# Decoder layer on 8 cores: first half of the q and k weights on ScalarE's queue, epsilon inside the statistics, orders laid anew

### What does this kernel compute?

```python
def _layernorm(x, axis=-1, eps=1e-05):
    m = jnp.mean(x, axis=axis, keepdims=True)
    v = jnp.var(x, axis=axis, keepdims=True)
    return (x - m) / jnp.sqrt(v + eps)

# x, ctx: (16, 256, 256); 16 heads of 16; hidden 768
# self attention, causal, scores / sqrt(256):
x = _layernorm(x + softmax(mask(q @ k.T / 16)) @ v @ w_o)
# cross attention over ctx, with biases, scores / 4:
x = _layernorm(x + softmax(q @ k.T / 4) @ v @ Wo.T + bo)
# gated feed-forward with integer weights times 1/127:
x = _layernorm(x + (silu(x @ wg.T) * (x @ wu.T)) @ wd.T)
```

### What does the change do?

`qk0` is asked for by ScalarE as its first instruction, and SyncE no longer asks for it, so `qk1` is SyncE's second transfer. The buffer of statistics has nine numbers for each tile instead of six: a third group with count 0, mean 0 and D * EPS as its sum of squares is written once at the start. bn_aggr over nine numbers then gives the variance with epsilon inside, and the separate addition of epsilon is gone (12 VectorE instructions of 128x1). GpSimd writes the constants of the cross values (`ones.cv`) before it makes the selection matrix. x of sequence 0 is rounded on ScalarE instead of VectorE, and the orders of all engines, with the banks of PSUM, are laid anew. The diff, cut to the beginning and parts of the tables and all of the code:

```diff
     "pe": """
-        project.s0.0@01 project2.s0.0 project.s0.1@23 project2.s0.1 stack.sq0.0@45 project.s1.0@67 stack.sk0.0@01
-        project2.s1.0 stack.sq0.1@45 scores.s0.0@23 stack.sk0.1@01 scores.s0.1@67 scores.s0.2@45 stack.sq1.0@23
+        project.s0.0@01 project2.s0.0 project.s0.1@23 project2.s0.1 project.s1.0@45 stack.sk0.0@67 stack.sq0.0@01
+        project2.s1.0 stack.sq0.1@23 scores.s0.0@67 stack.sk0.1@01 scores.s0.1@45 scores.s0.2@23 stack.sq1.0@67
...
     "act": """
-        round.sk0.0 round.sq1.0 project.s0.0.1 stack.sq0.1 round.sv.0 stack.sk0.0 project.s1.0 stack.sq0.2.3
+        round.x0.0 project.s0.0 round.sv.0 project.s0.1 stack.sk0.0 stack.sq0.0 project.s1.0 stack.sq0.2.3
...
     "dve": """
-        const.clear.0.1 round.x0.0 roundlo.x0.0 round.sq0.0 roundlo.sk0.0 round.sk1.0 roundlo.sq1.0 roundlo.sk1.0
-        round.x1.0 project.s0.0 roundlo.x1.0 const.copies.0 stack.sq0.0 project.s0.1 stack.sk0.1 project.s1.0
+        const.clear.0 roundlo.x0.0 round.sq0.0 round.sk0.0 roundlo.sk0.0 const.clear.1 round.sq1.0 round.sk1.0
+        roundlo.sk1.0 round.x1.0 roundlo.x1.0 project.s0.0 const.copies.0 project.s0.1 stack.sk0.1 stack.sq0.1
...
     "pool": """
-        const.select.0 ones.cv.0 roundlo.sq0.0 const.mask.0 round.ck.0 roundlo.sv.0 round.cq.0 round.cv.0 round.ctx1.0
-        roundlo.ctx1.0 roundlo.cq.0 exps.s0.0 ones.sv.0 exps.s0.1.2.3 round.ctx0.0 exps.s0.4.5.6.7 roundlo.ctx0.0
+        ones.cv.0 const.select.0 roundlo.sq0.0 roundlo.sq1.0 const.mask.0 ones.sv.0 roundlo.sv.0 round.ctx1.0
+        round.cv.0 roundlo.cv.0 exps.s0.0 roundlo.cq.0 exps.s0.1.2.3 roundlo.ctx0.0 exps.s0.4.5.6.7 roundlo.ctx1.0
...
-        bn = sb("bn", [P, QT, 6])
+
+        bn = sb("bn", [P, QT, 9])
...
-        spread = {name: sb("spread_" + name, [P, TT]) for name in ("x1", "x2", "y")}
...
-            for name in ("x0", "qk0", "qk1", "x1", "sv", "ck", "ctx0", "ctx1", "cv"):
+            for name in ("x0", "qk1", "x1", "sv", "ck", "ctx0", "ctx1", "cv"):
                 load(name)
...
         @block.scalar
         def _(act):
+            nc.scalar.dma_start(staged["qk0"], halves[0]).then_inc(arrived["qk0"], 16)
             for step in ORDERS["act"]:
...
                 if step == ("const", "clear", 1):
                     for t in (ident_between, causal, ident, one_row):
                         nc.vector.memset(t[:], 0.0)
+                    nc.vector.memset(bn[:, :, 6:8], 0.0)
+                    nc.vector.memset(bn[:, :, 8:9], D * EPS)
                     nc.vector.memset(half[:], -0.5).then_inc(sem["constants_dve"], 1)
...
-                    own(nc.vector.bn_stats(bn[:, n, :], rows[:, t, :]))
-                    own(nc.vector.bn_aggr(norms[which][:, t, :], bn[:, n, :]))
-                    nc.vector.tensor_scalar(spread[which][:, t:t + 1], norms[which][:, t, 1:2], EPS, None, ALU.add).then_inc(sem["spread"], 1)
+                    own(nc.vector.bn_stats(bn[:, n, 0:6], rows[:, t, :]))
+                    nc.vector.bn_aggr(norms[which][:, t, :], bn[:, n, :]).then_inc(sem["spread"], 1)
...
-                    nc.gpsimd.tensor_tensor(rstds[which][:, t:t + 1], spread[which][:, t:t + 1], half[:], ALU.pow).then_inc(sem["rstd"], 1)
+                    nc.gpsimd.tensor_tensor(rstds[which][:, t:t + 1], norms[which][:, t, 1:2], half[:], ALU.pow).then_inc(sem["rstd"], 1)
```

More of the change, by code:

```diff
@@ L51 @@
     "pe": """
-        project.s0.0@01 project2.s0.0 project.s0.1@23 project2.s0.1 stack.sq0.0@45 project.s1.0@67 stack.sk0.0@01
-        project2.s1.0 stack.sq0.1@45 scores.s0.0@23 stack.sk0.1@01 scores.s0.1@67 scores.s0.2@45 stack.sq1.0@23
-        scores.s0.3@01 project.s1.1@67 scores.s0.4@45 scores.s0.5@23 maxima.s0.0@01 project2.s1.1 stack.sk1.0@01
-        scores.s0.6@45 value.sv.0@23 scores.s0.7@67 exps.s0.0@01 value2.sv.0 scores.s1.0@45 maxima.s0.1@67
-        exps.s0.1@01 scores.s1.1@23 exps.s0.2@67 exps.s0.3@45 scores.s1.2@01 scores.s1.3@23 exps.s0.4@67 exps.s0.5@45
@@ L57 @@
[L57 to L76, removed]
@@ L77 @@
-        chunk.1.3@45 down.0.4 chunk2.1.3 chunk.1.4@01 down.0.5 chunk.1.5@67 chunk2.1.4.5 down.1.0@45 down.1.1.2.3.4.5
+        project.s0.0@01 project2.s0.0 project.s0.1@23 project2.s0.1 project.s1.0@45 stack.sk0.0@67 stack.sq0.0@01
+        project2.s1.0 stack.sq0.1@23 scores.s0.0@67 stack.sk0.1@01 scores.s0.1@45 scores.s0.2@23 stack.sq1.0@67
+        scores.s0.3@01 project.s1.1@45 scores.s0.4@23 scores.s0.5@67 maxima.s0.0@01 project2.s1.1 stack.sk1.0@01
+        scores.s0.6@23 value.sv.0@67 scores.s0.7@45 exps.s0.0@01 value2.sv.0 scores.s1.0@23 maxima.s0.1@45
@@ new lines @@
+        exps.s0.1@01 scores.s1.1@67 exps.s0.2@45 exps.s0.3@23 scores.s1.2@01 scores.s1.3@67 exps.s0.4@45 exps.s0.5@23
+        weigh.s0.0@0 weigh.s0.1 exps.s0.6@45 exps.s0.7@67 stack.sk1.1@12 stack.sq1.1@03 normalise.s0.0@45 weigh.s0.2@6
+        weigh.s0.3 scores.s1.4@01 maxima.s1.0@23 turn.s0.0@45 normalise.s0.1@67 scores.s1.5@23 output.s0.0@45
+        scores.s1.6@01 turn.s0.1@67 output.s0.1 scores.s1.7@23 output.s0.2 exps.s1.0@67 output.s0.3 exps.s1.1@01
+        value.sv.1@23 exps.s1.2@67 maxima.s1.1@45 exps.s1.3@01 value2.sv.1 project.ck0.0@67 transpose.x1.1@45
@@ new lines @@
+        transpose.x1.0@01 project2.ck0.0 exps.s1.4@23 project.cq0.0@45 exps.s1.5@01 project2.cq0.0 weigh.s1.0@2
+        weigh.s1.1 exps.s1.6@67 stack.ck0.0@34 stack.cq0.0@05 exps.s1.7@12 normalise.s1.0@67 weigh.s1.2@3
+        scores.c0.0@12 weigh.s1.3 scores.c0.1@45 turn.s1.0@67 normalise.s1.1@01 output.s1.0@23 scores.c0.2@67
+        scores.c0.3@45 turn.s1.1@01 output.s1.1.2 stack.ck0.1@01 output.s1.3 stack.cq0.1@45 project.ck1.0@67
+        maxima.c0.0@23 project2.ck1.0 scores.c0.4@01 value.cv.0@45 transpose.x1.2@23 transpose.x1.3@67 value2.cv.0
@@ new lines @@
+        exps.c0.0@01 scores.c0.5@67 project.cq1.0@23 exps.c0.1@45 scores.c0.6@01 project2.cq1.0 exps.c0.2@67
+        exps.c0.3@45 scores.c0.7@01 stack.cq1.0@23 stack.ck1.0@45 maxima.c0.1@01 stack.cq1.1@67 stack.ck1.1@23
+        scores.c1.0@45 scores.c1.1@01 weigh.c0.0@6 weigh.c0.1 scores.c1.2@23 exps.c0.4@01 scores.c1.3@45 exps.c0.5@67
+        exps.c0.6@23 normalise.c0.0@01 scores.c1.4@67 maxima.c1.0@45 exps.c0.7@01 scores.c1.5@23 scores.c1.6@45
+        weigh.c0.2@6 weigh.c0.3 scores.c1.7@01 turn.c0.0@45 exps.c1.0@23 normalise.c0.1@67 value.cv.1@45
@@ new lines @@
+        maxima.c1.1@01 exps.c1.1@23 value2.cv.1 output.c0.0@67 turn.c0.1@01 exps.c1.2@23 output.c0.1 exps.c1.3@45
+        output.c0.2 exps.c1.4@01 output.c0.3 exps.c1.5@23 weigh.c1.0@4 exps.c1.6@56 exps.c1.7@01 weigh.c1.1
+        weigh.c1.2@7 transpose.x2.0@23 transpose.x2.1@56 weigh.c1.3 normalise.c1.0@01 chunk.0.0@45 normalise.c1.1@23
+        chunk.0.1@67 turn.c1.0@01 chunk2.0.0 turn.c1.1@23 chunk2.0.1 output.c1.0@01 chunk.0.2@23 output.c1.1
+        chunk2.0.2 output.c1.2 chunk.0.3@67 output.c1.3 chunk.0.4@45 chunk2.0.3 chunk.0.5@23 chunk2.0.4.5 down.0.0@01
@@ L78 @@
+        down.0.1 transpose.x2.2@67 transpose.x2.3@45 down.0.2.3 chunk.1.0@67 down.0.4 chunk2.1.0 chunk.1.1@45 down.0.5
+        chunk.1.2@23 chunk2.1.1 chunk.1.3@67 chunk2.1.2 chunk.1.4@01 chunk2.1.3 chunk.1.5@45 chunk2.1.4.5 down.1.0@23
+        down.1.1.2.3.4.5
 """,
     "act": """
-        round.sk0.0 round.sq1.0 project.s0.0.1 stack.sq0.1 round.sv.0 stack.sk0.0 project.s1.0 stack.sq0.2.3
-        stack.sk0.3.2 stack.sq1.0.1 maxima.s0.0 project.s1.1 stack.sk1.0.1 exps.s0.0 value.sv.0 maxima.s0.1
@@ L82 @@
[L82 to L86, removed]
@@ L87 @@
-        unweigh.c1.1 transpose.x2.0.1 table.silu.0 gate.0.0 split.0.0 gate.0.1.2.3 split.0.1 gate.0.4 split.0.2
-        transpose.x2.3.2 split.0.3.4 gate.0.5 gate.1.0.1 split.0.5 gate.1.2 split.1.0 gate.1.3 split.1.2.1.3
-        gate.1.4.5 split.1.4.5
+        round.x0.0 project.s0.0 round.sv.0 project.s0.1 stack.sk0.0 stack.sq0.0 project.s1.0 stack.sq0.2.3
+        stack.sk0.2.3 stack.sq1.0.1 round.cq.0 maxima.s0.0 project.s1.1 stack.sk1.1.0 round.ctx0.0 exps.s0.0
+        value.sv.0 maxima.s0.1 exps.s0.1.2.3.4 round.ck.0 exps.s0.5.6.7 stack.sq1.2.3 unweigh.s0.1 maxima.s1.0
@@ new lines @@
+        turn.s0.0.1 exps.s1.0.1.2 maxima.s1.1 exps.s1.3 transpose.x1.1.0 raw.ck0.0 exps.s1.4 raw.ck0.1 project.cq0.0.1
+        exps.s1.5.6 stack.ck0.0 exps.s1.7 unweigh.s1.1 turn.s1.0.1 stack.ck0.3.2 stack.cq0.3.2 maxima.c0.0 raw.ck1.0.1
+        transpose.x1.3.2 value.cv.0 exps.c0.0.1 project.cq1.0.1 exps.c0.3.2 stack.cq1.1 stack.ck1.1 maxima.c0.1
+        stack.cq1.3 stack.ck1.2.3 unweigh.c0.0 exps.c0.4.5.6 maxima.c1.0 exps.c0.7 unweigh.c0.1 turn.c0.0 exps.c1.0
+        maxima.c1.1 exps.c1.1 value.cv.1 exps.c1.2.3.4.5.6.7 transpose.x2.0.1 unweigh.c1.1 table.silu.0 turn.c1.1
@@ L90 @@
+        gate.0.0.1.2 split.0.1.0.2 gate.0.3.4 split.0.3 gate.0.5 split.0.4 transpose.x2.2.3 split.0.5 gate.1.0
+        split.1.0 gate.1.1.2 split.1.1 gate.1.3 split.1.2 gate.1.4 split.1.3 gate.1.5 split.1.4.5
 """,
     "dve": """
```

(28 more changed lines are left out.)

### What does the profiler show before the change?

How to read it: one execution, slowest core, us unless ns; L and a number is a source line. 1 busy time by engine, 2 the same in 40 slices (tenths; PEclk the granted TensorE clock), 3 DMA queues, 4 the chain that set the end, 5 groups by cost and what they waited for, 6 DMA issues and landing times.

```text
span 113.0 us, 3386 instructions; the slowest of 8 cores (112.1 to 113.0 us)
## 1 busy us (share of the span) xinstructions
PE 100.7 (89%) x1419; PEld 82.3 (73%) x1419; DVE 88.2 (78%) x177; ACT 68.0 (60%) x124; POOL 47.4 (42%) x78
## 2 busy tenths in 40 slices
PE   6788999999999989989979898999999998999900
PEld 2267988987678977757968765687655997999800
DVE  4629799989998863899888999796486479648881
ACT  4112984797824867931879958749896455446300
POOL 2563429399810575880249600004060038006730
PEclk9999999999999999999999999999999999999995
DMA  2998970000000008008004400000000000000022
GB/s 73 182 294 286 293 256 16 9 3 6 0 3 9 0 3 273 17 0 268 17 3 131 154 3 0 6 3 3 6 0 0 6 0 0 0 6 0 3 93 93
DMA packets 3647, 7.10 MB, mean 63 GB/s; under 512 B 496, under 2 KB 1584, under 8 KB 3632
## 3 DMA queue, kind: packets, MB, share of 16 engines
q1 hardware_dynamic: 3200, 4.53, 13.2%
q0 software_dynamic: 432, 2.36, 6.4%
HBM read 6.29 MB, written 0.52 MB: 60 GB/s over the span
## 4 chain that ended last, share of the span: by engine, by line
PE 45%; DVE 30%; ACT 7%; DMA 5%; POOL 5%; issue 3%; SPq 1%; POOLq 1%; ACTq 0%
PE psum L509 17%; DVE neg_max L956 12%; DMA probs<-halves_dram 5%; ACT probs L847 4%; PE psum L683 4%; PE psum L747 3%; PE psum L606 3%; PE psum L663 3%; PE psum L518 3%; POOL stack_ck L1118 3%; PE psum L643 2%; DVE bn L1016 2%; PE psum L636 2%; PE psum L761 2%; PE psum L633 2%
## 5 line engine op out<-in xcount | busy, mean ns | idle before, releaser
L956 DVE TENSOR_REDUCE neg_max<-psum 128x6 f32<-128x768 f32 (+1 forms) x32 | 33.5, 1086 | 1.6 <-PE psum L627 1.1
L847 ACT ACTIVATE probs<-psum 128x768 f32<-128x768 f32 (+1 forms) x32 | 27.9, 920 | 4.6 <-PE psum L666 3.7
L1136 POOL TENSOR_SCALAR_AFFINE_SELECT probs<-probs 128x512 f32<-128x512 f32 x16 | 10.5, 670 | 9.3 <-ACT probs L847 9.1
L1118 POOL TENSOR_TENSOR stack_ck<-hidden,stack_q 128x256 fp32r<-128x256 f32 x7 | 5.1, 740 | 14.0 <-ACT stack_q L862 14.0
L509 PE MATMUL psum<-w_whole,o_turned 64*128 64x256 f32 x64 | 10.0, 395 | 0.2 <-DVE neg_max L956 0.2
L1114 POOL TENSOR_TENSOR rstd_x<-spread_x,half 128x1 f32<-128x1 f32 x8 | 4.8, 604 | 11.4 <-DVE spread_x L1018 11.4
L858 ACT ACTIVATE x_in<-psum 128x256 f32<-128x256 f32 x12 | 4.6, 385 | 7.1 <-PE psum L747 3.9
L683 PE MATMUL psum<-probs,values_cv 128*32 128x256 f32 x128 | 8.2, 384 | 0.1
L1098 POOL TENSOR_TENSOR values_cv<-values_cv,b_vo 128x512 f32<-128x512 f32 x2 | 2.6, 1286 | 13.1 <-ACT values_cv L782 13.1
L627 PE MATMUL psum<-stack_ck,stack_q 64*128 64x256 f32 x64 | 7.5, 316 | 0.3 <-ACT stack_q L777 0.2
L998 DVE TENSOR_TENSOR hidden<-x_in,psum 128x256 f32<-128x256 f32 x12 | 4.9, 419 | 3.6 <-ACT x_in L858 3.5
(11 more groups left out here) (142 smaller groups left out, 293.2 us busy)
## 6 DMA issues: line engine op xcount, KB each, us to landing
gate_up<-gate_up_dram POOLq DMA_DIRECT2D x2, 768.0 KB, 5.8
down_w<-down_dram POOLq DMA_DIRECT2D x1, 768.0 KB, 5.2
o_un<-x_turned_dram SPq DMA_DIRECT2D x2, 256.0 KB, 4.4
probs<-halves_dram SPq DMA_DIRECT2D x2, 256.0 KB, 4.7
r<-ctx_turned_dram SPq DMA_DIRECT2D x2, 256.0 KB, 7.2
x<-blocks_dram SPq DMA_DIRECT2D x2, 256.0 KB, 8.6
x_in<-x_dram SPq DMA_DIRECT2D x1, 512.0 KB, 9.7
w_whole<-blocks_dram SPq DMA_DIRECT2D x2, 256.0 KB, 10.3
```

Source lines behind the costliest of these rows:

```text
L847: nc.scalar.activation(probs[:, slot:slot + 2, 0:width], two_banks(step)[:, :, 0:width], ACT.Exp, scale=CROSS_SCALE if what[0] == "c" else ...
L956: nc.vector.tensor_reduce(of_both, two_banks(step)[:, :, 0:(512 if what[0] == "c" else 3 * P)] .rearrange("p i (t k) -> p i t k", t=blocks ...
L1118: nc.gpsimd.tensor_tensor(h_lo[:, n, cols(what)], hidden[:, (HK * what + n) % HRING, :], h_hi[:, n, cols(what)].bitcast(f32), ALU.subtract ...
L1136: nc.gpsimd.affine_select(out=on_diagonal, in_=on_diagonal, compare_op=ALU.is_ge, fill=0.0, base=0, pattern=[[0, 4], [1, P]], channel_mult ...
```

### How long did it take before?

| | |
|---|---|
| median of 3 runs | 114.88 us |
| profiled execution's own time | 114.7 us |
| span of the profiled core (core 2) | 113.0 us |
| TensorE matmul busy | 100.7 us (89%) |
| VectorE busy | 88.2 us (78%) |
| ScalarE busy | 68.0 us (60%) |
| GpSimd busy | 47.4 us (42%) |
| chain that ended last: PE, DVE, ACT, DMA, POOL | 45%, 30%, 7%, 5%, 5% |
| mean granted TensorE clock, cores 0 to 7 | 0.982 to 0.993 |

### Faster or slower?

Run time went up by 2.4%.

The kernel after takes 117.53 us (median of 4 runs, 117.15 to 118.13), the kernel before 114.76 us beside it: ratio 1.0235, 95% interval 1.0192 to 1.0278. The change makes it slower by 2.8 us. The profiled execution took 117.4 us; its slowest core is core 0 with a span of 115.6 us, against 112.7 us for core 0 before.

The account below looks back on a forecast made before the run. The prediction saw TensorE waiting for weights in the first 10 us, then TensorE and VectorE nearly full. Gains of 0.6 (start), 0.7 (statistics) and 0.2 us sum to 1.5 us: 113.4 us, range 112.2 to 114.8.

Parts of the forecast that it names:

- the first half on another queue moves the second one up, worth 0.9 us: At the start: second half of q and k weights may land one transfer earlier, 1 to 3 us, of which 0.9 us counts.
- x arriving later beside the first half may take 0.3 us: At the start: x landing later beside the first half of the weights may take 0.3 of the 0.9 us gain.
- the other side: Start and full stretch: x shares DMA engines, lands 0.7 us later, new orders cost 0.6 us: 115.7 us; slower given 0.10.
- epsilon in the statistics, 0.7 us: Statistics: one VectorE instruction fewer each, about 0.25 us a pair, four pairs on the chain, 1.0 us at most, perhaps 0.7.
- the orders of the middle stages, 0: Middle stages: the engines' orders, laid anew, counted as 0 with a wide margin.
- x's rounding moved off VectorE and values_cv cleared ahead, 0.2 us: Moving x's rounding off VectorE and clearing values_cv ahead were together counted as a gain of 0.2 us.

### Why was the prediction wrong?

Forecast was 113.4 us, a gain of 1.5 us; measured were 117.53 us against 114.76 us, a loss of 2.8 us.

**The main cause.** Asking for the first half of the q and k weights on ScalarE's queue makes x of sequence 0 land late, by up to 2.2 us on the slow cores, and the late start then runs at half clock. With that one line put back on SyncE's queue and all else as changed, the ratio to the kernel before is 0.9905 (0.9845 to 0.9965); with that one line alone put into the kernel before it is 1.0289 (1.0184 to 1.0394). The account of core 0, by its own marks:

```
first matmul of the projections   6.11 -> 8.17 us               +2.06
clock at 0.50 in the first 15 us  33.46 - 31.10 us              +2.36
rest up to the first statistic    31.10 - 30.96 us              +0.14
from the first statistic on       75.63 -> 73.97 us             -1.66
span                              112.7 -> 115.6 us             +2.90
```

The 31.10 us are from the kernel after with 17 instead of 11 warm-up matmuls, in which core 0 starts as late (8.41 us) but stays at full clock; 30.96 us is core 0 before (6.11 to 37.07 us). The whole kernel with the 17 warm-ups has a ratio of 1.0043 (0.9966 to 1.0121) to the kernel before, in place of 1.0235. All these spans are of single profiled executions.

**Step "the first half on another queue moves the second one up, worth 0.9 us": one core's wait taken for all.** The prediction read the wait for the second half on core 2, and there it is real: from the first matmul to the last of its first four groups of twelve it takes 4.30 us, against 3.41 to 3.52 us on the four cores with an early x when the kernel before has only this transfer moved. But on the other seven cores before, the stretch takes 3.21 to 3.62 us, so there was next to nothing to win, and they span up to 112.8 us where core 2 spans 113.0 us. As the slowest core sets the time, removing this wait alone could give about 0.2 us in this execution. After, TensorE of core 0 goes from its first group of projections to the second at 11.80 us with no wait for weights, so the transfer did move up; it is paid for by the one ahead of it.

**Step "x arriving later beside the first half may take 0.3 us": mis-sized.** x is rounded at 3.62 to 4.08 us before and at 4.54 to 6.27 us after, and the first matmul moves from 5.64 to 6.11 us to 6.43 to 8.17 us, 2.06 us on core 0. An issue 0.4 us earlier buys nothing when the same DMA engines carry both: between 2 and 4 us core 0 moved 0.53 MB before and 0.46 MB after, only that before x was all but through by then, and after it was three transfers of which none was complete. The Trainium skill says so on the page "DMA: Bandwidth & Descriptors", section "Rules for kernel authors": spreading DMAs over several issuing engines brings no bandwidth, as they all run on the same 16 DMA engines and interleave. The traffic rows of this case agree, with 0.25 and 0.21 MB on the two queues in place of 0.53 MB on one. When x was rounded, a core had moved 0.49 to 0.55 MB before and 0.74 to 0.87 MB after, the whole first half among them on each of the eight. The prediction did name the other side, x 0.7 us later, and took it for an outside chance of 0.10; as the slowest core sets the time, it is the latest of eight landings that counts, and that was 2.2 us later.

**The step that was missing: the clock.** The prediction has no term for TensorE's clock. Before, the granted clock in the rows is 1.00 throughout the first 16 us on every core. There real work comes close behind the warm-up, by 6.11 us at the latest (on core 2 the idle stretch between them is 0.63 us). After, TensorE of core 0 is idle for 2.92 us behind a warm-up that ends at 5.25 us, and the clock is at 0.50 from about 8 to 14 us. Groups of four matmuls of 64x256 started every 0.23 us at the one level and every 0.43 us at the other. That costs 2.36 us, more than the 2.06 us by which the first matmul came later. The length of the idle stretch alone does not decide it: on another core after, 0.86 us were followed by the fall, and in the kernel with 17 warm-ups stretches of up to 1.71 us were not. That there are these two levels, 1.2 and 2.4 GHz, is also on the page "TensorE: Matmul & The Clock Gate" of the Trainium skill, in "Part 1: The HAM clock gate"; the rows of 0.50 and 1.00 agree.

**Step "epsilon in the statistics, 0.7 us": right mechanism, mis-sized.** With that part alone in the kernel before, the intervals between statistics shrink by 0.48, 0.23, 0.00, 0.41 and 0.45 us, 1.57 us in sum. The prediction counted the gap from addition to power, about 0.25 us a pair. What it left out is that the addition waits for the end of the aggregation: before, it starts 0.03 us after that end, and the next bn_stats follows it; now the next bn_stats starts 0.09 us before the aggregation has ended. The second bn_stats starts 0.57 us after the first and not 0.75 us, and the last pair, to the end of its norm, takes 2.26 us and not 2.75 us. The larger aggregation costs 0.02 us (0.20 against 0.18) and not 0.05 us. The ratio of the runs, 0.9873 (0.9722 to 1.0023), does not settle it; the traces do, as from the first statistic to the end all eight cores take 73.96 to 74.22 us with this part and 75.54 to 75.72 us without.

**Step "the orders of the middle stages, 0": right from the first statistic on.** To the end it is 74.04 us with the new orders and 73.97 us with the old ones, both with the shorter statistics. From the first matmul to the first statistic, on cores at full pace, it is 31.30 to 32.08 us with the new orders and the queue put back, and 30.93 to 32.34 us with the old orders (medians 31.58 and 31.21 us), so a loss of some 0.4 us may lie there; it is within the spread of the cores.

**Step "x's rounding moved off VectorE and values_cv cleared ahead, 0.2 us": not found, and the wrong way once x is late.** After, ScalarE rounds x in 0.62 us, VectorE then makes its low part in 0.69 us and only then rounds the weights, and from x's rounding to the first matmul it takes 1.89 to 1.90 us on each core. In the old order, with the weights landed beside x, it is 1.46 us (6.94 to 8.40 us): the new order of the start costs 0.44 us more once x is what is waited for. Core 0 before took 2.03 us, as it waited for the weights, so these 0.44 us lie hidden in the account above. What clearing values_cv ahead is worth was not measured by itself.

### What carries over to other kernels?

Before a transfer is moved to another queue, list what the first matmul waits for and in which order these land: a second queue brings no bandwidth, it only takes the order away. Here x, asked for first, came only when the transfer beside it was through too. Read a wait on all cores before counting it, since one that only one core has is worth no more than the distance to the next core. Where a warm-up covers the wait for the first data, look how long its end and the first real matmul are apart on the slowest core; a delay of 2 us there cost as much again in clock. A dependent small instruction on VectorE costs more than its own 0.15 us: with the wait ahead of it, taking one out of each statistic saved up to 0.5 us a pair, and nothing at one of the five places.

### What did the runs show of the hardware?

The DMA traffic of most cores nearly stops once in the first microseconds, in both kernels. On core 2 before:

```profile
3.00:4.00 1.00, 1.00 (x4) 0.31 (x3) 0.32 (x1) 0.00 (x0) 1.00 (x3) 1.00 1.84 313
4.00:5.00 1.00, 1.00 (x5) 0.28 (x3) 0.96 (x2) 0.41 (x1) 0.33 (x2) 1.00 0.39 23
5.00:6.00 1.00, 0.37 (x5) 0.33 (x4) 0.87 (x3) 0.00 (x0) 0.38 (x1) 1.00 0.70 205
```

It is 23 GB/s between 4 and 5 us and 313 GB/s ahead of it; on core 0 after it was 16 GB/s between 5.0 and 5.5 us. Before, x was through by then on all cores. After, it was not on core 0, whose x (rounded at 6.27 us) came behind the pause. The pause does not explain the other late cores: core 6 moved at least 115 GB/s from 3.00 to 5.75 us, and its x was rounded at 5.57 us. What makes the pause stays open, and so does why some cores move less in the first 4 us.

The granted clock in the rows is 1.00 from the start, but the warm-up matmuls (128x512) start every 0.43 us at first and every 0.22 us only later: on core 2 before from 3.98 us, on core 0 after from 4.43 us. On five cores before, no warm-up matmul reached the faster pace, but the real matmuls did by 7 us. On core 7 of the kernel after with the first half asked for by SyncE again, they did not: TensorE was idle for 0.51 us behind the warm-up, the first four real matmuls took 0.80 us, and the work went on at half pace to 13.5 us, with 1.00 in the rows all the while:

```profile
10.05 0.63 PE L509 MATMUL psum<-turned_x_hi,w_hi 64*128 64x256 f32 x4
10.48 0.63 PE L509 MATMUL psum<-turned_x_hi,w_lo 64*128 64x256 f32 x4
```

So in the first microseconds TensorE's pace has to be read from the starts of its matmuls; a recorded 1.00 does not show it there. It also means that a short warm-up can end before the engine is up to pace, which is a second way in which 17 warm-ups may help beside filling the idle stretch; on core 0 after it was not at work, as its last warm-ups ran at the faster pace.
